# Expert retrieval without gathers: dense products over both tables, one-hot picking and spreading

## The edit

The residual stays in `XT`, and the store of it goes. The retrieval is cut into three phases, each over all 16 tiles.

1. `up`, `down`, `similar` and the choice of experts, for blocks of 256 tokens. The expert number is split in two: chunk (number // 128) and row (number % 128). Both, and the softmax weight, are turned to pair-major order by small matmuls (`pairs`); the row numbers also go through DRAM and come back broadcast to all partitions.
2. The whole `down_embed` table is multiplied by every token (`dense`, 32 chunks of 128 experts). VectorE makes a one-hot matrix of the rows; `pick`, one matmul for each token (K 128, 64 columns of stationary operand, 32 columns moving), leaves 32 values for each choice, and a one-hot mask of the chunk picks one of them.
3. `scatter`, two matmuls for each token (K 64, 64 stationary columns, 32 moving), spreads the 64 weights over all 4096 experts, and `combine` multiplies that by the whole `up_embed` table.

The layers behind read `XT` and use the memory of `HQ` where it was the other way round. The core of the diff:

```diff
-            e.wait_ge(l_x,4*(NT//TL))
-            e.dma_start(xs.rearrange('p d (b t) -> p d b t',b=NB),XT).then_inc(s_xs,16)
-            e.wait_ge(s_xs,16)
...
+        deT=mem[:,0:8192].rearrange('p (k e) -> p k e',k=2); ue=mem.rearrange('p (c d) -> p c d',c=32)
+        R=sb('r_mem',[128,8192]); HF=HQ.rearrange('p d n -> p (d n)')
+        hT=R[:,0:4096].rearrange('p (k n) -> p k n',k=2); U=R[:,4096:8192].rearrange('p (m n) -> p m n',m=16)
+        kbd=R[:,0:1024].rearrange('p (m a n) -> p m a n',a=2,n=64); keys=R[:,1024:1536].rearrange('p (m n) -> p m n',n=64)
+        Zs=[x.rearrange('p (t c) -> p t c',c=32) for x in (R[:,4096:8192],mem[:,8192:12288])]
+        Ws=[x.rearrange('p (c t) -> p c t',t=128) for x in (R[:,4096:8192],R[:,0:4096])]
+        A1=mem[:,12288:14336].rearrange('p (j c) -> p j c',c=32); rB=mem[:,14336:16384].bitcast(F16)
+        BT=HF.rearrange('p (q b j s) -> p q b j s',q=4,b=2,j=16); Bp=HF.rearrange('p (q j r) -> p q j r',q=4,j=16)
+        sel=sb('p_sel',[128,2048]); al=sel[:,0:512].rearrange('p (h x) -> p h x',h=8); eq=sel[:,512:1536].rearrange('p (s n i) -> p s n i',s=2,i=8)
+        AW=sel[:].rearrange('p (j c) -> p j c',c=32)
...
+            def rows(i):
+                e.wait_ge(s_r,i+1)
+                e.dma_start(rows_d[i].rearrange('(t s) -> t s',s=64),r16[:,i%2,:]).then_inc(s_rd[i%2],16)
+            def spread(n):
+                i,q=n//4,n%4
+                if n>=NTL*4: return
+                if n>=2: e.wait_ge(s_bt,n-1)
+                else: e.wait_ge(s_m,1)
+                e.wait_ge(s_rd[i%2],(i//2+1)*16)
+                e.dma_start(rB[:,(n%2)*2048:(n%2+1)*2048].rearrange('p (b x) -> p b x',b=2),rows_d[i].rearrange('(b q x) -> q b x',b=2,q=4)[q].partition_broadcast(128)).then_inc(s_rb[n%2],16)
+            rows(0); spread(0); spread(1)
+            for i in range(1,12): rows(i)
+            e.wait_ge(s_u,8*NS)
+            for x in range(4): e.dma_start(deT[:,:,x*1024:(x+1)*1024],de_d[:,:,x*1024:(x+1)*1024]).then_inc(s_de[x],16)
+            rows(12); rows(13)
+            for n in range(2,10): spread(n)
+            rows(14)
+            for n in range(10,14): spread(n)
+            rows(15)
+            for n in range(14,4*NTL): spread(n)
+            for x in range(8):
+                if x==0: e.wait_ge(s_z,8*NTL)
+                if x==4: e.wait_ge(s_t,4*NTL)
+                if x==6: e.wait_ge(s_red,NTL)
+                e.dma_start(ue[:,x*4:x*4+4,:],ue_d[:,x*4:x*4+4,:]).then_inc(s_ue[x],16)
...
-                        e.indirect_dma_start(ring[u%NR][k],None,emb_d,IND(ixs[:,i%2,g*4+k:g*4+k+1],0),bounds_check=4095,oob_is_err=False).then_inc(s_ga[u%NR][k],16)
...
+            def up(s):
+                for m in range(16):
+                    n=s*8+m//2
+                    if m%2==0 and n>=2: e.wait_ge(s_uc,2*(n-1))
                     for dd in range(4):
-                        x=T.matmul(psu[s%2][:,(m%2)*128:(m%2+1)*128],wup[:,dd,m*128:(m+1)*128],HQ[:,dd,i*128:(i+1)*128],start=dd==0,stop=dd==3)
-                x.then_inc(s_u,1)
...
+            def down(s):
+                e.wait_ge(s_uc,16*s+16)
+                if s>=1: e.wait_ge(s_hc,2*s)
+                for m in range(2):
+                    for cc in range(16):
+                        x=T.matmul(psd[:,m*256:(m+1)*256],wdn[:,cc,m*128:(m+1)*128],U[:,cc,:],start=cc==0,stop=cc==15)
+                x.then_inc(s_h,1)
...
-            def combine(i,g):
-                u=i*NGR+g
-                if g==0 and i>=2: e.wait_ge(s_oc,i-1)
-                for k in range(4):
-                    e.wait_ge(s_dg,u*4+k+1)
-                    T.matmul(pso[i%2][:,:],dg[:,g%2,k,:],ring[u%NR][k][:,256:768],start=g==0 and k==0,stop=g==NGR-1 and k==3).then_inc(s_free,1)
...
+            def pairs(i):
+                e.wait_ge(s_cr,3*i+3)
+                if i>=1: e.wait_ge(s_pm,i)
+                for y in range(3):
+                    for b in range(2):
+                        x=T.matmul(psq[b*64:(b+1)*64,y*64:(y+1)*64],CR[:,i%2,y,:],K.ident[:,b*64:(b+1)*64],start=True,stop=True)
+                x.then_inc(s_pq,1)
...
+            def dense(i,c4):
+                if i>=NTL: return
+                n=i*8+c4
+                if n>=3: e.wait_ge(s_zc,n-2)
+                if i==0 and c4%2==0: e.wait_ge(s_de[c4//2],16)
+                for y in range(4):
+                    for k in range(2):
+                        x=T.matmul(psz[n%3][:,y*128:(y+1)*128],deT[:,k,(c4*4+y)*128:(c4*4+y+1)*128],hT[:,k,i*128:(i+1)*128],start=k==0,stop=k==1)
+                x.then_inc(s_z,1)
+            def pick(i,q):
+                n=i*4+q
+                if q==0: e.wait_ge(s_zc,8*i+8)
+                e.wait_ge(s_bt,n+1)
+                if n>=2: e.wait_ge(s_pr,n-1)
+                else: e.wait_ge(s_simr,15)
+                for j in range(16):
+                    for b in range(2):
+                        x=T.matmul(pst[n%2][b*64:(b+1)*64,j*32:(j+1)*32],BT[:,q,b,j,:],Zs[i%2][:,b*64+q*16+j,:],start=True,stop=True)
+                x.then_inc(s_t,1)
+            def scatter(i,q):
+                if i>=NTL: return
+                n=i*4+q
+                e.wait_ge(s_aw,i+1); e.wait_ge(s_bp,n+1)
+                if n>=2: e.wait_ge(s_wc,2*(n-1))
+                else: e.wait_ge(s_simr,NTL)
+                for j in range(16):
+                    for b in range(2):
+                        for h in range(2):
+                            x=T.matmul(psw[b][n%2][h*64:(h+1)*64,j*32:(j+1)*32],Bp[b*64:(b+1)*64,q,j,h*64:(h+1)*64],AW[b*64:(b+1)*64,q*16+j,:],start=True,stop=True)
+                x.then_inc(s_W,1)
+            def combine(i,q):
+                if q==0:
+                    e.wait_ge(s_wc,8*i+8)
+                    if i>=2: e.wait_ge(s_x,i-1)
+                    elif i==1: e.wait_ge(s_pm,NTL)
+                for cc in range(q*8,q*8+8):
+                    if i==0 and cc%4==0: e.wait_ge(s_ue[cc//4],16)
+                    for dd in range(4):
+                        x=T.matmul(pso[i%2][:,dd*128:(dd+1)*128],ue[:,cc,dd*128:(dd+1)*128],Ws[i%2][:,cc,:],start=cc==0 and dd==0,stop=cc==31,skip_group_check=True)
+                if q==3: x.then_inc(s_o,1)
...
+            for s in range(NS):
+                up(s)
+                if s==0: key_rows()
+                if s>=2: pairs(2*s-4); pairs(2*s-3)
+                if s>=1: similar(2*s-2); similar(2*s-1)
+                down(s)
+            similar(NTL-2); similar(NTL-1)
+            for c4 in range(8): dense(0,c4)
+            pairs(NTL-4); pairs(NTL-3)
             for i in range(NTL):
-                for g in range(NGR):
-                    combine(i,g)
-                    if g==3 and i>=1: turn(i-1)
-                    if 2<=g<10: up(i+2,g-2)
-                    elif 10<=g<14: down(i+2,g-10)
-                    elif g==14: similar(i+2)
-            turn(NTL-1)
+                for q in range(4):
+                    dense(i+1,2*q)
+                    pick(i,q)
+                    dense(i+1,2*q+1)
+                if i==1: pairs(NTL-2)
+                if i==3: pairs(NTL-1)
+            for q in range(4): scatter(0,q)
+            for i in range(NTL):
+                for q in range(4):
+                    combine(i,q)
+                    scatter(i+1,q)
...
-            def diagonal(i,g):
-                u=i*NGR+g; j=i%2
-                e.wait_ge(s_zw,u+1)
-                A.activation(cf[:,j,g*4:g*4+4],zw[:,j,g*4:g*4+4],ACT.Silu).then_inc(s_c,1)
-                e.wait_ge(s_c,u+1)
-                for k in range(4):
-                    if u>=2: e.wait_ge(s_free,(u-2)*4+k+1)
-                    A.activation(dg[:,g%2,k,:],K.ident[:],ACT.Copy,scale=cf[:,j,g*4+k:g*4+k+1]).then_inc(s_dg,1)
...
+            def store(i,c4):
+                if i>=NTL: return
+                n=i*8+c4
+                e.wait_ge(s_z,n+1)
+                if c4==0 and i>=2: e.wait_ge(s_t,4*i-4)
+                A.activation(Zs[i%2][:,:,c4*4:c4*4+4].rearrange('p t c -> p c t'),psz[n%3][:,:].rearrange('p (c t) -> p c t',c=4),ACT.Copy).then_inc(s_zc,1)
...
+            def spread(i,q):
+                n=i*4+q
+                e.wait_ge(s_W,n+1)
+                if q==0 and i>=2: e.wait_ge(s_o,i-1)
+                for b in range(2):
+                    A.activation(Ws[i%2][:,:,b*64+q*16:b*64+q*16+16].rearrange('p c j -> p j c'),psw[b][n%2][:,:].rearrange('p (j c) -> p j c',c=32),ACT.Copy).then_inc(s_wc,1)
...
-                    V.tensor_tensor_reduce(ring[u%NR][k][:,0:256],ring[u%NR][k][:,0:256],hN[:,j,:],1.0,0.0,ALU.mult,ALU.add,z[:,j,cc:cc+1]).then_inc(s_z,1)
...
+            def rows_hot(n):
+                if n>=4*NTL: return
+                i,q=n//4,n%4
+                e.wait_ge(s_rb[n%2],(n//2+1)*16)
+                if i>=1: e.wait_ge(s_t,n-3)
+                else: e.wait_ge(s_u,8*NS)
+                V.tensor_scalar(HF[:,q*2048:(q+1)*2048],rB[:,(n%2)*2048:(n%2+1)*2048],iop[:,0:1],None,ALU.is_equal).then_inc(s_bt,1)
+            def chunks_hot(i):
```

(211 more changed lines are left out.)

54 lines of the change are left out of this document (18 added, 36 removed).

## The computation

```python
h = silu(hidden_states @ W_up.T + b_up) @ W_down.T + b_down        # 512 -> 2048 -> 256
q = (h @ W_q.T).reshape(b, t, 2, 8, 64)                            # two halves, 8 heads
sim = einsum('pbthn,hkpn->pbthk', q, keys)                         # 64 keys per half and head
scores, idx = top_k(sim, 8)
# 8 x 8 sums of the two halves' scores per head; the best 8 of the 64 give
sc, indices                                                        # expert = 64*ix + iy, 0..4095
de = down_embed[indices]; ue = up_embed[indices]
z = silu(einsum('btd,bthkd->bthk', h, de) * softmax(sc))
out = einsum('bthk,bthkd->btd', z, ue)
x = x + out
```

## The kernel as it stood

| | |
|---|---|
| time, median of 3 runs | 5477.83 us (5457.74 to 5479.64) |
| span of the profiled execution | 5450.2 us |
| TensorE busy in the span | 4889.2 us (90%) |
| VectorE, ScalarE, GpSimd busy | 53%, 31%, 24% |
| moved by DMA | 526.85 MB, of it 415.00 MB by the gathers' queue |

### Profiler output for the unedited kernel

How to read it: one execution, slowest core, us unless ns; L and a number is a source line. 1 busy time by engine, 2 the same in 40 slices (tenths; PEclk the granted TensorE clock), 3 DMA queues, 4 the chain that set the end, 5 groups by cost and what they waited for, 6 DMA issues and landing times. The chain is left out here.

```text
span 5450.2 us, 172345 instructions
## 1 busy us (share of the span) xinstructions
PE 4889.2 (90%) x68768; PEld 3345.4 (61%) x68768; DVE 2879.8 (53%) x18366; ACT 1672.3 (31%) x7178; POOL 1330.7 (24%) x1881
## 2 busy tenths in 40 slices
PE   7899969799999999999985689989998997899978
PEld 3345644689999999999985655555555552344433
DVE  4110011488888888888887454444445443344411
ACT  1100111234444434444432233333333333233320
POOL 0010010000000000000001166666766666000000
PEclk7799979655555555555555799999999998899989
DMA  2202420000000000000010177878888888100000
GB/s 77 97 32 81 164 103 17 14 4 5 5 4 5 5 4 5 5 5 5 5 50 34 66 264 263 272 261 269 265 271 266 267 270 273 35 17 17 17 20 31
DMA packets 122820, 526.85 MB, mean 97 GB/s; under 512 B 27009, under 2 KB 39425, under 8 KB 117648
## 3 DMA queue, kind: packets, MB, share of 16 engines
q0 software_dynamic: 85632, 415.00, 22.9%
q1 hardware_dynamic: 34096, 96.87, 4.9%
q10 hardware_dynamic: 2304, 4.20, 0.2%
HBM read 490.34 MB, written 21.10 MB: 94 GB/s over the span
## 5 line engine op out<-in xcount | busy, mean ns | idle before, releaser
L952 POOL DMA_INDIRECT e_ring<-in_emb_dram,e_ix x680 | 698.5, 1027 | 304.6 <-issue 179.2
L623 PE MATMUL k_ps<-k_hl,k_wlo 128*128 128x8 f16 x16384 | 608.6, 169 | 154.8 <-ACT k_hl L699 150.2
L996 PE MATMUL e_o<-e_ring,e_dg 128*128 128x512 f32 x1360 | 651.1, 624 | 72.3 <-issue 51.7
L623 PEld LDWEIGHTS k_ps<-k_hl,k_wlo 128*128 128x128 f16 x16384 | 526.2, 105 | 239.8 <-ACT k_hl L699 175.0
L627 PE MATMUL k_ps<-k_hl,k_whi 128*128 128x16 f16 x16384 | 588.7, 174 | 0.1
L627 PEld LDWEIGHTS k_ps<-k_hl,k_whi 128*128 128x128 f16 x16384 | 516.2, 104 | 0.7 <-DVE k_lz L827 0.2
L996 PEld LDWEIGHTS e_o<-e_ring,e_dg 128*128 128x128 f32 x1360 | 260.6, 200 | 379.6 <-issue 334.4
L623 PE MATMUL g_ps<-g_hl,g_wlo 128*128 128x8 f16 x12288 | 436.7, 168 | 41.0 <-DVE g_hl L777 35.5
L1135 DVE CUSTOM_DVE_ANT_0 e_ring<-e_ring,p_hN 128x256 f32<-128x256 f32 x680 | 272.9, 426 | 341.2 <-DMA e_ring<-in_emb_dram,e_ix 308.2
L1050 ACT ACTIVATE e_dg<-ident,e_cf 128x128 f32<-128x128 f32 x1024 | 350.6, 393 | 333.2 <-PE e_o L996 211.5
L723 POOL TENSOR_TENSOR k_E<-k_D,k_p 128x32 f32<-128x32 f32 x256 | 64.5, 252 | 1586.8 <-DVE k_p L903 1586.7
(11 more groups left out here) (301 smaller groups left out, 8066.9 us busy)
## 6 DMA issues: line engine op xcount, KB each, us to landing
m_w<-in_w_dram SPq DMA_DIRECT2D x8, 2816.0 KB, 10.2
e_ring<-in_emb_dram,e_ix POOLq DMA_INDIRECT x680
m_w<-in_w2a_dram SPq DMA_DIRECT2D x8, 1280.0 KB, 12.6
XT<-in_emb_dram,e_ix POOLq DMA_INDIRECT x344
XT<-in_xT_dram SPq DMA_DIRECT2D x1, 4096.0 KB, 12.2
a_x<-in_x_nat_dram SPq DMA_DIRECT2D x4, 1024.0 KB, 18.0
expert_rows<-m_zero SPq DMA_DIRECT2D x1, 4096.0 KB, 24.0
m_xr<-expert_rows POOLq DMA_DIRECT2D x8, 512.0 KB, 4.0
```

The lines of the kernel that those rows point to most:

```text
L623: T.matmul(P[:,j,1,:],lo[:,kc,(m0+j)*128:(m0+j+1)*128],x[:,kc,0,:],start=(j==0 and kc==0),stop=False,skip_group_check=True)
L952: e.indirect_dma_start(ring[u%NR][k],None,emb_d,IND(ixs[:,i%2,g*4+k:g*4+k+1],0),bounds_check=4095,oob_is_err=False).then_inc(s_ga[u%NR][k],16)
L996: T.matmul(pso[i%2][:,:],dg[:,g%2,k,:],ring[u%NR][k][:,256:768],start=g==0 and k==0,stop=g==NGR-1 and k==3).then_inc(s_free,1)
```

## Expected

TensorE was taken to set the pace, so matmuls were counted: 336 + 64 + 760 + 720 + 40 us make a stage of about 1920 us, some 335 us more, less 13 for the store: 5800 us, range 5400 to 5980.

## Timing with the edit

Faster: a run takes 2.6% less time than it did.

The changed kernel takes 5337.51 us (median of 4 runs, 5328.57 to 5344.04) against 5478.74 us for the kernel before on the same chip: a ratio of 0.9742, 95% interval 0.9721 to 0.9763.

What follows compares the result with a forecast made beforehand.

Steps and rivals of the forecast that it cites:

- The small matmuls: `pick` and `scatter`, 2048 + 4096 matmuls: half the stationary columns take half the loading, 0.117 us each, 720 us in all.
- the other side: Small matmuls in separate halves and quarters overlap their loads: about 0.055 us each, 340 us in all; chance of faster 0.29.
- The gathers: Retrieval stage: TensorE sets the pace, gathers close behind; taking them away brings only the remaining 180 us of idle time.
- The big matmuls: TensorE after the change: `up` and `down` 336 us, `similar` 64, `dense` and new `combine` 817, perhaps 760 at full clock.
- Hidden engines: Retrieval phases: VectorE's selection masks and ScalarE's copies are shorter than TensorE's work in each phase and stay hidden.
- The store of the residual: The residual's store is removed, which saves 13 us.

## Looking back

### Why the prediction was wrong

The main cause of the outcome, 5337.5 us in place of 5478.7: the gathers' pace had cost the retrieval stage 262 us (1586 us with them, 1324 us in the kernel before with the gathers left out after the first 24), and the new dense scheme gives back only 147 us of that (1324 to 1471 us). Of the 147 us, 107 are more matmul time at nearly the same clock (1296 to 1403 us busy), and 41 more idle time (28 to 69 us). The dense scheme is that cheap because its 6144 small matmuls take 270 us; the prediction had 720 us for them and so forecast a slower kernel.

- **The small matmuls: the step that failed.** The prediction held that each of the 6144 `pick` and `scatter` matmuls would cost 0.117 us, the load of half the columns, one after the other, 720 us in all. They took 0.064 and 0.034 us, 270 us in all. That is 450 us too much, and the stage was forecast at 1920 us and lasted 1471, 449 us less: the errors of the other terms cancel (`dense` and `combine` 15 us below their 760, and 69 us of idle time where 40 us were allowed for all the rest). The load of 64 columns was priced rightly: with the picks put in an order that stays in one half of the array for 16 matmuls they cost 0.118 us each, and with the scatter matmuls ordered by quarters 0.116 us each where the clock was full. What failed was the view that loads queue up. Two neighbouring halves share that time (0.118 / 2 = 0.059, measured 0.064), four quarters share it (0.116 / 4 = 0.029, measured 0.034). The prediction named this as the other side, with 0.055 us each and 5415 us, and gave it too little weight. It also put halves and quarters at one price there: its 340 us are still 70 us above the 270 measured, most of it in the scatter matmuls.
- The Trainium skill says in "TensorEngine Tiling (Array Packing)", section "Tiling Modes", that different tiles can execute weight loads and matmuls in parallel; the two reorderings agree, 0.064 against 0.118 us and 0.034 against 0.116. In "TensorE: Matmul & The Clock Gate", section "LDWEIGHTS (loading the stationary operand)", it says that a load's time goes by its columns and not by its rows; that agrees too, in the price of a matmul that waits for its loads: 0.118 us with 128 rows and 0.116 with 64, both with 64 columns.
- **The gathers: a second step that failed, smaller.** It was said that TensorE sets the pace with the gathers close behind, so that taking them away brings only the 180 us of idle time. Leaving them out alone brought 262 us in the stage and 5193 us in all, so the gathers held TensorE back. The busy time of a TensorE that is kept waiting is no floor: the same 1024 matmuls of the old `combine` took 975 us at a clock of 0.93 and 910 us at 0.99. The limit was not the bytes: with a third of them the kernel before took 5495 us. This step did not move the forecast, which counted the matmuls of the changed kernel one by one.
- **The big matmuls: right.** `up` and `down` were put at 336 us and took 337 (225.2 + 111.8); `similar` at 64, measured 57; `dense` and the new `combine` at 760 us at the full clock, measured 745 (247.2 and 498.2, each line asked for alone).
- **Hidden engines: right in the main.** VectorE and ScalarE have 666 and 371 us of the 1471 and are short of TensorE in all three phases (in phase 2, for one, 227 and 142 us against 373). They show where phase 2 turns to phase 3: in that stretch of 33 us VectorE has 25.2 us to TensorE's 14.3. TensorE waits 16.7 us for VectorE's first weighted masks of phase 3, and 32.6 us in all for ScalarE's copies at the start of a tile's `combine`:

```profile
PE p_up L1041 <- DVE p_sel L1223: 16.7, 1, 16.7
PE p_pq L1051 <- ACT r_mem L1107: 16.3, 8, 2.1
PE p_dn L1051 <- ACT r_mem L1107: 16.3, 8, 2.1
```

- **The store of the residual: wrong, and small.** 13 us were to be saved by leaving it out. It had been hidden under the end of the scan, the stage ahead of the retrieval: in both kernels the first `up` matmul follows 2.0 us of idle after the scan's last one (first the kernel before, then the changed one):

```profile
3056.42 0.57 PE L627 MATMUL k_ps<-k_hl,k_whi 128*128 128x16 f16 x16
3059.05 6.14 PE L962 MATMUL p_up<-HQ,GRZ 128*128 128x128 f32 x30 [2.05 <-PEq L22]
```

```profile
3056.16 0.57 PE L624 MATMUL k_ps<-k_hl,k_whi 128*128 128x16 f16 x16
3058.77 6.52 PE L983 MATMUL p_up<-HQ,GRZ 128*128 128x256 f32 x16 [2.03 <-PEq L22]
```

### What to carry to other kernels

Price small matmuls by where they lie in the array: with neighbours in different halves or quarters, f32 matmuls of 64 stationary columns cost 0.064 and 0.034 us here, and in an order that stays in one place 0.118 us, so a loop order alone was worth 115 us for the picks and 525 us for the scatter (420 of these in the scatter, a part of it through a lower clock, and 98 in `combine`, which that clock slowed as well). Before dense work is set against a gather, find out what the gather costs by leaving it out: 1024 gathers cost 262 us here, more than the dense scheme saved, a third of the bytes saved nothing, and TensorE's own busy time shrank by 109 us once it was fed.

### What the runs showed of the hardware that was not expected

- With the scatter matmuls in another order the granted clock was another: 0.96 in phase 3 of the changed kernel, going round the four quarters, and 0.78 with 16 matmuls in one quarter after another, although TensorE was busy for 194 of 200 us there. It fell while these matmuls ran and rose again in `combine`: 1.00 in the first matmuls of such a group, 0.57 in its last 2.2 us, 0.50 in the first 4 us of the `combine` behind it. The order also stretched each group of scatter matmuls, from 2.0 to 7.9 us between two groups of `combine`; which of the two lowers the clock is not separated. With the picks put in one half after the other the clock of phase 2 is 0.98, where the changed kernel has 1.00.
- At the start of phase 3, after 16.7 us of idle, the clock is at half, 1.2 GHz. The first 256 scatter matmuls of the changed kernel all run at 0.50, though TensorE is busy for 9.8 of 10 us in the first stretch below; the clock rises after `combine` has begun at 3883 us (columns as in the first windows above):

```profile
3870.00:3880.00 10.00, 9.80 (x370) 9.67 (x366) 6.88 (x3) 5.94 (x6) 0.00 (x0) 0.50 0.02 5
3880.00:3890.00 10.00, 7.99 (x82) 7.86 (x79) 6.79 (x3) 1.92 (x2) 0.00 (x0) 0.64 0.01 2
3890.00:3900.00 10.00, 10.00 (x200) 9.84 (x200) 2.29 (x1) 1.99 (x2) 0.00 (x0) 1.00 0.01 2
```
